# A selective scan in two halves: products and scans per state, a written-out loop, and a new order of calls

**Profile.** How to read it: one execution, slowest core, us unless ns; L and a number is a source line. 1 busy time by engine, 2 the same in 40 slices (tenths; PEclk the granted TensorE clock), 3 DMA queues, 4 the chain that set the end, 5 groups by cost and what they waited for, 6 DMA issues and landing times. The chain is left out here.

```text
span 1334.3 us, 18512 instructions
## 1 busy us (share of the span) xinstructions
PE 1081.7 (81%) x5120; PEld 733.8 (55%) x5120; DVE 1149.3 (86%) x1291; ACT 917.5 (69%) x1358; POOL 985.3 (74%) x888
## 2 busy tenths in 40 slices
PE   4467898988989898888889888888878888866765
PEld 1245565565656565565657556565655656554633
DVE  1889999999999899999899999999999999998510
ACT  3653786878677687878768687777768786874422
POOL 3676887978777787878778797778779787776611
PEclk9776999999999899999999999999989999998958
DMA  5725152525323252624325352433425152431000
GB/s 187 270 79 183 42 189 84 194 58 176 103 90 133 89 191 57 219 58 138 109 65 188 86 192 57 157 103 94 145 89 189 57 192 78 128 111 31 1 8 9
DMA packets 64506, 154.49 MB, mean 116 GB/s; under 512 B 4912, under 2 KB 30320, under 8 KB 64112
## 3 DMA queue, kind: packets, MB, share of 16 engines
q1 hardware_dynamic: 64416, 153.56, 34.7%
HBM read 148.30 MB, written 6.82 MB: 116 GB/s over the span
## 5 line engine op out<-in xcount | busy, mean ns | idle before, releaser
L765 POOL TENSOR_TENSOR state<-state,bc_wide 128x1024 f32<-128x1024 f32 x256 | 612.7, 2408 | 121.0 <-DVE state L1067 120.2
L1067 DVE TENSOR_TENSOR_SCAN state<-decay,b_in 128x1024 f32<-128x1024 f32 x256 | 585.4, 2287 | 28.8 <-DVE b_in L1061 6.6
L356 ACT ACTIVATE decay<-delta,a_neg 128x512 f32<-128x512 f32 (+1 forms) x512 | 325.5, 710 | 47.3 <-POOL delta L775 41.2
L1061 DVE TENSOR_TENSOR b_in<-du,bc_wide 128x1024 f32<-128x1024 f32 x256 | 314.8, 1230 | 6.1
L1372 PE MATMUL y<-ident,state 128*128 128x128 f32 x2048 | 272.4, 282 | 30.8 <-POOL state L765 30.8
L1372 PEld LDWEIGHTS y<-ident,state 128*128 128x128 f32 x2048 | 240.8, 145 | 94.4 <-POOL state L765 54.6
L1390 PE MATMUL work<-hid_a,h 128*128 128x512 f32 x512 | 232.7, 603 | 11.8 <-ACT hid_b_hi L477 10.3
L1390 PEld LDWEIGHTS work<-hid_a,h 128*128 128x128 f32 x512 | 94.5, 192 | 129.7 <-issue 102.1
L1460 PE MATMUL work<-xn_t,w_conv 128*128 128x512 f32 x256 | 115.2, 603 | 0.9 <-ACT xn_t L375 0.9
L775 POOL TENSOR_TENSOR delta<-delta,sp_ln 128x512 f32<-128x512 f32 x32 | 40.6, 1269 | 99.7 <-DVE sp_ln L1129 99.7
L459 ACT ACTIVATE whole<-work,s 128x512 f32<-128x512 f32 x64 | 44.0, 688 | 97.4 <-PE work L1406 97.3
(11 more groups left out here) (101 smaller groups left out, 1528.0 us busy)
## 6 DMA issues: line engine op xcount, KB each, us to landing
bc_wide<-bc_rows SPq DMA_DIRECT2D x128, 1024.0 KB, 5.6
xh<-in_x SPq DMA_DIRECT2D x16, 256.0 KB, 6.7
x_res<-in_x SPq DMA_DIRECT2D x16, 256.0 KB, 6.9
out<-out_t SPq DMA_DIRECT2D x16, 256.0 KB, 2.4
h<-in_h SPq DMA_DIRECT2D x1, 1024.0 KB, 7.3
h_r<-h_raw SPq DMA_DIRECT2D x1, 1024.0 KB, 7.4
bc_rows<-dbl SPq DMA_DIRECT2D x16, 64.0 KB, 1.6
decay<-in_conv_w SPq DMA_DIRECT2D x1, 512.0 KB, 3.5
```

The costliest lines, as they stand in the source:

```text
L356: nc.scalar.activation(decay[:, u % A_SLOTS, k, k:], delta[:, c, k:], ACT.Exp, scale=a_neg[:, c, n:n + 1]).then_inc(decay_ready, 1)
L765: nc.gpsimd.tensor_tensor(state[:, slot, :, :], state[:, slot, :, :], bc_wide[:, g, 1, :, :], ALU.mult).then_inc(prod_ready, 1)
L1061: nc.vector.tensor_tensor(b_ps[:, :, :], du_ps[:, :].unsqueeze(1).to_broadcast([P, PAIR, SEQ]), bc_wide[:, g, 0, :, :], ALU.mult).then_inc ...
L1067: nc.vector.tensor_tensor_scan(both[0], both[1], both[2], 0.0, ALU.mult, ALU.add).then_inc(scan_done, 1)
```

**Old kernel.**

- time, median of 3 (range): 1342.49 us (1336.14 to 1342.9)
- the profiled execution: 1336.21 us, span 1334.3 us
- VectorE busy: 1149.3 us (86%), 1291 instructions
- TensorE matmuls busy: 1081.7 us (81%), 5120
- GpSimd busy: 985.3 us (74%), 888
- ScalarE busy: 917.5 us (69%), 1358

**Task.**

```python
xz = layernorm(layernorm(x)) @ W_in;  x_ssm, z = split(xz)
x_conv = silu(causal_conv(x_ssm))                  # 256 channels, 4 taps
dt_low, B_mat, C_mat = split(x_conv @ W_x)         # 64, 16, 16
delta = softplus(dt_low @ W_dt + b_dt)
def step(h, t):                                    # 16 states per channel
    h = exp(delta[t, :, None] * A) * h + delta[t, :, None] * B[t, None, :] * u[t, :, None]
    return h, sum(h * C[t, None, :], axis=-1)
y = (scan(step) + u * D) * silu(z)
x = x + layernorm(residual + y @ W_out)
h = silu(lin1(x')) * lin2(x');  h = gelu(lin3(h));  h = gelu(lin4(h))   # x' = layernorm(x)
out = x + layernorm(lin5(h))
```

**Change tried.** VectorE makes the two products of a unit first and then the two scans, 512 columns each; semaphores count states where they counted units. ScalarE writes whole `decay` rows, and may refill a row when its own state's scan is done. The loop over batches 4 to 13 is written out on every engine. On every engine calls change places: the list for VectorE is shown, those of the others are of the same kind (ScalarE starts `normed_rows` earlier, GpSimd's `both_norms` moves ahead, `weights_row` and the wide loads change order on the DMA queue, TensorE groups its layers' calls in twos).

```diff
 def all_steps(engine, head, step, tail):
     head(Step(0, 0))
-    with engine.Fori(LOOP_FROM // 2, 14 // 2) as pair:
-        step(Step(pair, 0))
-        step(Step(pair, 1))
+    for i in range(LOOP_FROM, 14):
+        step(Step(i // 2, i % 2))
     tail(Step(BATCH // 2, 0))
...
                         act.wait_ge(delta_ready, b * DC + c + 1)
-                        wait(act, scan_done, unit_of(b, u) - A_SLOTS + 1)
-                        nc.scalar.activation(decay[:, u % A_SLOTS, k, k:], delta[:, c, k:], ACT.Exp,
+                        wait(act, scan_done, (unit_of(b, u) - A_SLOTS) * PAIR + k + 1)
+                        nc.scalar.activation(decay[:, unit_of(b, u) % A_SLOTS, k, :], delta[:, c, :], ACT.Exp,
                                              scale=a_neg[:, c, n:n + 1]).then_inc(decay_ready, 1)
...
-                    wait(dve, scan_done, whole_unit)
                     dve.wait_ge(wide_loaded[g], (b + 1) * 16)
-                    nc.vector.tensor_tensor(b_ps[:, :, :], du_ps[:, :].unsqueeze(1).to_broadcast([P, PAIR, SEQ]),
-                                            bc_wide[:, g, 0, :, :], ALU.mult).then_inc(input_ready, 1)
-                    dve.wait_ge(decay_ready, (whole_unit + 1) * PAIR)
-                    dve.wait_ge(input_ready, whole_unit + 1)
+                    for k in range(PAIR):
+                        wait(dve, scan_done, (whole_unit - 1) * PAIR + k + 1)
+                        nc.vector.tensor_tensor(b_ps[:, k, :], du_ps[:, :], bc_wide[:, g, 0, k, :], ALU.mult).then_inc(input_ready, 1)
                     wait(dve, y_added, whole_unit - H_SLOTS + 1)
-                    both = [t.rearrange("p k t -> p (k t)") for t in (state[:, slot, :, :], decay[:, u % A_SLOTS, :, :], b_ps[:, :, :])]
-                    nc.vector.tensor_tensor_scan(both[0], both[1], both[2], 0.0, ALU.mult, ALU.add).then_inc(scan_done, 1)
+                    for k in range(PAIR):
+                        dve.wait_ge(decay_ready, whole_unit * PAIR + k + 1)
+                        dve.wait_ge(input_ready, whole_unit * PAIR + k + 1)
+                        nc.vector.tensor_tensor_scan(state[:, slot, k, :], decay[:, whole_unit % A_SLOTS, k, :], b_ps[:, k, :], 0.0,
+                                                     ALU.mult, ALU.add).then_inc(scan_done, 1)
...
             def step(s):
+                units(s, 0, [1])
                 gate(s, -1, 1)
-                units(s, 0, range(2, 4))
+                units(s, 0, [2])
+                result_stats(s, -2)
                 deltas(s, 0, 1)
-                result_stats(s, -2)
                 add_residual(s, -1)
                 o1_stats(s, -1)
-                units(s, 0, [4])
+                units(s, 0, range(3, 5))
                 x2_stats(s, -1)
                 units(s, 0, range(5, 7))
...
                 units(s, 0, range(9, 16))
                 delta_u(s, 1, 0)
-                units(s, 1, range(0, 2))
+                units(s, 1, [0])
```

More of the change, by code:

```diff
@@ L282, in head @@
                 store_rows(s, 0)
-                load_wide(s, 0, range(0, 8))
+                load_wide(s, 0, range(0, 3))
+                weights_row(s, 0)
+                load_wide(s, 0, [4])
+                load_wide(s, 0, [3])
+                load_wide(s, 0, [6])
+                load_wide(s, 0, [5])
+                load_wide(s, 0, [7])
                 load_x(s, 2)
@@ L286, in head @@
                 store_rows(s, 1)
-                load_wide(s, 1, range(0, 5))
-                weights_row(s, 0)
-                load_wide(s, 1, range(5, 8))
+                load_wide(s, 1, range(0, 3))
+                load_wide(s, 1, [4])
+                load_wide(s, 1, [3])
+                load_wide(s, 1, [6])
+                load_wide(s, 1, [5])
+                load_wide(s, 1, [7])
                 load_x(s, 3)
@@ L292, in head @@
                 store_rows(s, 2)
-                load_wide(s, 2, range(0, 7))
-                store_out(s, 0)
+                load_wide(s, 2, range(0, 3))
+                load_wide(s, 2, [4])
+                load_wide(s, 2, [3])
+                load_wide(s, 2, [6])
+                load_wide(s, 2, [5])
                 load_wide(s, 2, [7])
@@ L298, in head @@
                 store_rows(s, 3)
-                load_wide(s, 3, range(0, 7))
-                store_out(s, 1)
+                load_wide(s, 3, range(0, 3))
+                load_wide(s, 3, [4])
+                store_out(s, 0)
+                load_wide(s, 3, [3])
+                load_wide(s, 3, [6])
+                load_wide(s, 3, [5])
                 load_wide(s, 3, [7])
@@ L304, in head @@
                 store_rows(s, 4)
-                load_wide(s, 4, range(0, 5))
+                load_wide(s, 4, range(0, 3))
+                load_wide(s, 4, [4])
+                store_out(s, 1)
             def step(s):
-                load_wide(s, 0, range(5, 7))
-                store_out(s, -2)
+                load_wide(s, 0, [3])
+                load_wide(s, 0, [6])
+                load_wide(s, 0, [5])
                 load_wide(s, 0, [7])
@@ L313, in step @@
                 store_rows(s, 1)
-                load_wide(s, 1, range(0, 5))
+                load_wide(s, 1, range(0, 3))
+                load_wide(s, 1, [4])
+                store_out(s, -2)
             def tail(s):
-                load_wide(s, -2, range(5, 7))
-                store_out(s, -4)
+                load_wide(s, -2, [3])
+                load_wide(s, -2, [6])
+                load_wide(s, -2, [5])
                 load_wide(s, -2, [7])
@@ L321, in tail @@
                 store_rows(s, -1)
-                load_wide(s, -1, range(0, 7))
-                store_out(s, -3)
+                load_wide(s, -1, range(0, 3))
+                load_wide(s, -1, [4])
+                store_out(s, -4)
+                load_wide(s, -1, [3])
+                load_wide(s, -1, [6])
+                load_wide(s, -1, [5])
                 load_wide(s, -1, [7])
                 load_residual(s, -1)
+                store_out(s, -3)
                 store_out(s, -2)
@@ L634, in head @@
                 exp_table()
-                decays(s, 3, range(10, 14))
+                decays(s, 3, range(11, 15))
                 first_gelus(s, 2, range(0, 2))
                 exp_table()
-                decays(s, 3, range(14, 16))
-                decays(s, 4, range(0, 2))
+                decays(s, 3, [15])
+                decays(s, 4, [0])
                 first_gelus(s, 2, range(2, 4))
+                gated_rows(s, 3, 0)
                 exp_table()
[L642 to L645, removed]
+                decays(s, 4, [1])
+                second_gelus(s, 2, range(0, 2))
                 softplus_parts(s, 4, 1)
+                second_gelus(s, 2, range(2, 4))
+                exp_table()
+                decays(s, 4, [2])
             def step(s):
-                second_gelus(s, -2, [3])
-                exp_table()
-                decays(s, 0, range(4, 6))
+                normed_rows(s, 1)
                 softplus_logs(s, 0, 1)
                 gated_rows(s, -1, 1)
-                normed_rows(s, 1)
-                decays(s, 0, range(6, 9))
+                decays(s, 0, range(3, 7))
                 finish(s, -2)
+                decays(s, 0, range(7, 9))
                 o1_normed(s, -1)
-                decays(s, 0, [9])
+                decays(s, 0, range(9, 11))
                 x_conv_silu(s, 1, 0)
@@ L918, in head @@
                 x2_normed(s, 0)
-                products(s, 1, range(4, 9))
+                products(s, 1, range(4, 8))
+                outer_norm(s, 1)
+                products(s, 1, [8])
+                pre_root(s, 3)
+                scale_last(s, 0)
+                both_norms(s, 3)
                 add_logs(s, 2, 0)
-                outer_norm(s, 1)
-                pre_root(s, 3)
                 products(s, 1, range(9, 11))
-                lower_first_gelus(s, 0, range(0, 2))
-                products(s, 1, range(11, 13))
+                lower_first_gelus(s, 0, [0])
+                products(s, 1, [11])
+                lower_first_gelus(s, 0, [1])
+                products(s, 1, [12])
                 lower_first_gelus(s, 0, range(2, 4))
                 products(s, 1, range(13, 16))
-                both_norms(s, 3)
-                products(s, 2, range(0, 3))
+                products(s, 2, range(0, 2))
+                root(s, 0, "fin", yn_ready)
                 add_logs(s, 2, 1)
-                root(s, 0, "fin", yn_ready)
+                products(s, 2, [2])
                 root(s, 1, "o1", o1n_ready)
@@ L937, in head @@
                 x2_normed(s, 1)
-                products(s, 2, range(4, 9))
+                products(s, 2, range(4, 8))
+                outer_norm(s, 2)
+                products(s, 2, [8])
+                pre_root(s, 4)
+                both_norms(s, 4)
                 add_logs(s, 3, 0)
-                outer_norm(s, 2)
-                pre_root(s, 4)
```

(153 more changed lines are left out.)

311 lines of the change are left out of this document (151 added, 160 removed).

**Predicted.** The prediction took VectorE to bound the kernel, busy 149.90 of 160 us in steady state. It summed 1342.5 - 56 (units) - 3.5 (loop) - 5 (waits) + 10 (TensorE) = 1288 us, between 1267 and 1313.

**Outcome.** The edit saved 3.1% of the run time.

The kernel takes 1303.44 us after the change (median of four runs, 1285.86 to 1312.1), against 1339.78 us before it (median of four, 1336.14 to 1342.9). The ratio is 0.9687 with a 95% interval of 0.9636 to 0.9739; it leaves out the slowest of the four runs, 1312.1 us, which counts as disturbed. That run is also the profiled one: between the two traces the span falls from 1334.3 to 1310.3 us, by 24.0 us, so what the traces show is less than the whole gain.

A forecast was written before the change was run, and what follows sets the result against it.

The forecast's parts named there:

- A unit of 3.42 us: VectorE's product-and-scan units: with no dependent neighbours, 2 x (0.58 + 1.13) = 3.42 us where a unit took 3.64, saving 0.22 us.
- The fixed part of 0.07 us a scan: VectorE's scans: 0.07 us taken off 2.20 us before dividing by 1024 columns, giving 2.08 ns a column, half a scan 1.13 us.
- 56 us from 256 units: VectorE's units over the whole kernel: saving 0.22 us on each of 256 units was to save 56 us.
- TensorE's pressure, 10 us given back: TensorE's layers: at 71.5 us a batch its 64 us fill 90%, so waits appear and cost about 10 us.
- The loop, 3.5 us: Gate product on VectorE: the written-out loop was to take away the 3.5 us that it waited for issue.
- Shorter waits, about 5 us: VectorE's waits of bn_x (29.5 us) and lo_max (17.6 us) for GpSimd: the new order was to save a few us, summed as 5.

**Why the prediction was right in its direction, and where its sizes were off.**

**The main cause of the outcome.** The kernel became 36 us faster by the medians. The written-out loop and the new order of calls bring most of it: with the units (product and scan of two states) in 1024-column pieces as before and these two kept, the kernel took 1307.1 us against 1338.9 us, 32 us less. The loop alone brought 8.7 us (1338.75 to 1330.03 us), so the order on all engines brought about 23. The part that the prediction put first, the split of products and scans, brought 4 us by the medians on top of loop and order, 10 by the ratios (their intervals, 0.9636 to 0.9739 and 0.9731 to 0.9794, touch), and nothing measurable by itself (1336.97 us, ratio 0.9946 to 1.0006). It made the units cheaper and lost most or all of that again to VectorE's products du (delta times x_conv, both in SBUF), which stood still while GpSimd read. By itself it took 45 us off the units and put 40 us on the du products; on top of loop and order it took 43 us off the units and put 14 us on the du products and 18 us on the waits of the gate (the product with z_gate) behind them. With those of the second chunk made in a way in which none stood still, the kernel took 1266.05 us with split units and 1310.49 us with joined ones: 44.4 us is what the split is worth there.

**A unit of 3.42 us: right.** Its time was forecast from operations that need nothing of the one ahead, 2 x (0.58 + 1.13) us, and the trace has 3.42 us (0.59 and 1.12 us a piece). The fixed part of 0.07 us a scan in that estimate stood on no row; scans of 2.20 and 1.12 us give 0.04. The reason given is shown as well: with the same four pieces in the order product, scan, product, scan, a unit took 3.86 us and the kernel 1370.75 us.

**56 us from 256 units: this term was mis-sized.** The measured worth is 43 us (joined against split units with loop and order the same, added up from start to start: 922.9 against 880.2 us). The step that failed is "256 of them save 56": 0.22 us is the saving from unit to unit, and only 147 of the units stand directly ahead of another unit. Where another operation follows, the 1024-column scan already gave way after 2.20 us, and the saving is 0.09 us at the median; 147 x 0.23 and 109 x 0.09 us are 43.6.

**TensorE's pressure, 10 us given back: the size was near, the cause was wrong.** The idle time ahead of the gate rose from 7.7 to 25.8 us, all of it now for TensorE. But with the du products of the second chunk made in two steps it fell to 6.7 us while a batch took 71.2 us, and not 75: TensorE could follow. The step failed in blaming an engine filled to 90%. 17 of the 25.8 us are eleven waits of 1.56 or 1.57 us, each behind a long du product: TensorE stood still for 3.10 to 3.48 us because its input came late, its granted clock fell from 1.00 to 0.50, and the 16 matmuls that the gate needs took 3.62 us where they take 1.91. With joined units, after four pauses of 3.43 to 3.47 us in which the clock stayed at 1.00, the gate didn't wait.

**What the prediction missed: du.** Its sum had no term for the du products, as if each would go on costing the 0.68 us of the one in its timeline, although the group's row of before had a mean of 1132 ns. That mean, 1.7 times the usual one, was the sign: five products of 3.28 to 3.62 us. After the change 14 of 32 took 3.55 to 3.76 us, and the group cost 62.6 us where it cost 36.2.

In this case's traces VectorE's product of two inputs in SBUF stands still while GpSimd multiplies tensors in SBUF; its copy from SBUF to PSUM, at the same moment, took 0.68 us. The Trainium skill, "SBUF — State Buffer", section "Who interferes with whom", says: "A DVE instruction with two SBUF inputs contends with a GpSimd instruction that reads SBUF", and that one with at most one such input, outside the two-port modes, doesn't. The trace agrees with both: 3.58 us against 0.68 and 0.70 us. It goes the other way round too: with the pieces in the order product, scan, product, scan, 31 of GpSimd's products of states began while a du product ran and took 2.71 to 2.76 us, and the other 225 took 2.34 to 2.41 us.

**The loop, 3.5 us: mis-sized.** These 3.5 us of issue did vanish, but the kernel with only the loop written out was 8.7 us faster (interval of the ratio 0.9901 to 0.9951).

**Shorter waits, about 5 us: mis-sized by far.** In the kernel with joined units the statistics of x2 waited 25 us less than in the kernel before with only the loop written out (6.4 against 31.7 us of idle time), since two units now stand where one stood while GpSimd makes x2. At the start the order gave nothing: the wait for lo_max (21.4 us) went, and waits of 13.5 us for the load of xh and 12.4 us more for ScalarE's sp_abs came in its place. The new orders were not taken apart by engine, so it is not shown that VectorE's is the one that matters.

**The sum.** 1288 us was forecast and 1303.4 measured, within the range of 1267 to 1313. That the total came so close is in good part luck: the 56 us of the split, nearly the whole forecast gain, were all but lost, and loop and order, priced at 8.5 us, brought 32. Errors of opposite sign met in it: 25 us of du, 13 us of units and 8 us of the gate's waits were missed on one side, and about 23 us of loop and order on the other. They don't add up to the 15 us exactly, since they are read from traces of single executions.

**What to carry to other kernels.**

Where one instruction needs the result of the one just ahead, split the pair and put the pieces so that no neighbours depend on each other; halving alone, product, scan, product, scan, made this kernel 67 us slower than the other order. Then look at an operation's mean beside its median: one that takes five times its usual time and is counted as busy is a wait that no list shows, here of a VectorE operation with two SBUF inputs on GpSimd. A copy of one input to PSUM, a 0.68 us operation more, was worth 37 us with split units; with joined ones it brought nothing (1307.1 and 1310.5 us), so such a step has to be measured where it is to stand. Where an engine seems too slow, look at its granted clock before calling it full. And price a saving per unit only for the units whose neighbours are the ones that it was read from.

**What the hardware showed that was not expected.**

**How long du stands still.** It doesn't only wait for the GpSimd product that is running. Worked out from start times in the traces, with GpSimd's product of states at 2.35 to 2.38 us ("only split" is the kernel before with split units and nothing else, "only loop" the one with the loop written out and nothing else, "joined" the kernel after with joined units):

| du issued after the start of GpSimd's running product | du took |
|---|---|
| 0.80 to 0.97 us (only split) | 1.95 to 2.13 us, or 4.36 to 4.42 us |
| 1.48 to 1.51 us (only split, after) | 3.73 to 3.76 us |
| 1.68 to 1.70 us (after) | 3.55 to 3.60 us, 13 of 13 |
| 1.89 to 1.97 us (before, only loop, joined) | 1.0 us, or 3.28 to 3.38 us |
| 2.08 to 2.19 us (before, only split, only loop, after) | 0.75 to 0.85 us |

Three single cases lie between these rows: 3.89 us at 1.32, 3.62 us at 1.60 and 3.55 us at 1.73 us.

At 1.69 us the rest of the running product is 0.68 us; with the whole next one, 2.35 us, and du's own 0.6 us that makes the 3.6 us measured. At 0.9 us, 1.95 us is the rest of the running one and du itself, and 4.4 us is one product more. So VectorE gets its turn at one end of a GpSimd product and misses it at another, and from 2.08 us on it got it every time in those four kernels; two cases at 2.03 and 2.05 us with joined units took 3.2 us. A tenth of a microsecond in the moment at which it asks can be worth 2.4 us. But the moment doesn't decide alone: at 0.92 to 0.96 us and at 1.89 to 1.93 us both outcomes occur. What else decides between the two engines was not tested.

**The overlap of neighbours.** A 512-column scan took 1.20 us and was followed after 1.12 us by an operation that needs nothing of it; a 1024-column one took 2.29 us and was followed after 2.20 us. The Trainium skill, "VectorE: DVE Perf Modes", section "The DRAIN you can't avoid", says that the next operation waits for the pipeline to empty, and that one which isn't held starts earlier; the rows here are of the second kind.
